# Seam rows of a depthwise convolution: 96 partitions and one channel group per transfer, on GpSimd's queue

## What was changed

The order of the 96 partitions of `seam_x` becomes (channel in group, image, row) in place of (image, row, channel), and that of the 48 partitions of `seam_u` becomes (row, image, channel) as the constants `seams` and `seam_taps` are laid out anew. A load then fills all 96 partitions for one group and one cut (48 transfers of 96 KB as before), and a store empties 24 partitions for one group, cut and row (96 transfers of 24 KB in place of 24 of 96 KB). GpSimd issues both: the loads of groups 0 and 1 at the start, those of group g + 2 when group g's seams have been computed, and then group g's stores once the image stores of its six channels have landed. PE waits for its own group's loads, by two semaphores that alternate.

```diff
--- before.py
+++ after.py
@@ -40,8 +40,8 @@
             shifts[w * P + (r * GS + c)[ok], t, w * P + pos[ok]] = 1.0
 
     rows = np.stack([np.tile(np.eye(64, k=1 - dy), (2, 1)) for dy in range(3)], axis=1).astype(np.float32)
-    seams = np.stack([np.kron(np.eye(B), np.kron(np.eye(4, k=1 - dy)[:, 1:3], np.eye(SEAM))) for dy in range(3)],
-                     axis=1).astype(np.float32)
+    seams = np.stack([np.einsum("ij,kl,rs->ikrslj", np.eye(SEAM), np.eye(B), np.eye(4, k=1 - dy)[:, 1:3]
+                                ).reshape(SEAM * B * 4, 2 * B * SEAM) for dy in range(3)], axis=1).astype(np.float32)
     group = np.kron(np.eye(C // 3), np.ones((3, 3))).astype(np.float32) / np.float32(3)
     centre = (np.eye(C) - 1.0 / C).astype(np.float32)
     mean = np.full((C, C), 1.0 / C, np.float32)
@@ -1192,15 +1192,12 @@
         seam_x = k.sb("v_seam_x", [KS, NS, CUTS, W + 2])
         seam_u = k.sb("v_seam_u", [MS, NS, CUTS, W])
         pc = [k.ps(f"v_pc{i}", [128, 2, W]) for i in range(2 * GROUPS)]
-        consts, zeroed, built, banded, made, acted, seam_in, seam_built, seam_made, seam_acted, seam_out = (
-            k.sem("v_" + n) for n in ("consts", "zeroed", "built", "banded", "made", "acted", "seam_in",
-                                      "seam_built", "seam_made", "seam_acted", "seam_out"))
+        consts, zeroed, built, banded, made, acted, seam_built, seam_made, seam_acted, seam_out = (
+            k.sem("v_" + n) for n in ("consts", "zeroed", "built", "banded", "made", "acted", "seam_built",
+                                      "seam_made", "seam_acted", "seam_out"))
+        seam_in = [k.sem(f"v_seam_in{g}") for g in range(2)]
         x_in = [k.sem(f"v_x_in{s}") for s in range(SLOTS)]
         u_out = [k.sem(f"v_u_out{s}") for s in range(SLOTS)]
-        def by_group(rows_of):
-
-            return rows_of.rearrange("(g c) b h w -> c g b h w", c=SEAM)
-
         with nc.Block() as block:
             @block.sync
             def _(sp):
@@ -1237,23 +1234,30 @@
 
                 for s in range(SLOTS):
                     sp.wait_ge(u_out[s], (C // SLOTS + 1) * (16 * B))
-                sp.wait_ge(seam_acted, len(CUT_PARTS) * NS)
-                for b in range(B):
-                    for r in range(2):
-                        for cut in range(CUTS):
-                            first = (b * 2 + r) * SEAM
-                            sp.dma_start(by_group(u)[:, :, b, 63 + 64 * cut + r, :],
-                                         seam_u[first:first + SEAM, :, cut, :]).then_inc(seam_out, 16)
-                sp.wait_ge(seam_out, 16 * 2 * CUTS * B)
 
             @block.gpsimd
             def _(pool):
-                for b in range(B):
-                    for r in range(4):
-                        for cut in range(CUTS):
-                            first = (b * 4 + r) * SEAM
-                            pool.dma_start(seam_x[first:first + SEAM, :, cut, 1:W + 1],
-                                           by_group(xc)[:, :, b, 62 + 64 * cut + r, :]).then_inc(seam_in, 16)
+                def load(g):
+                    for cut in range(CUTS):
+                        first = 62 + 64 * cut
+                        pool.dma_start(seam_x[:, g, cut, 1:W + 1],
+                                       xc[g * SEAM:(g + 1) * SEAM, :, first:first + 4, :]).then_inc(seam_in[g % 2], 16)
+
+                load(0)
+                load(1)
+                for g in range(NS):
+
+                    pool.wait_ge(seam_acted, len(CUT_PARTS) * (g + 1))
+                    if g + 2 < NS:
+                        load(g + 2)
+                    for s in range(SLOTS):
+                        pool.wait_ge(u_out[s], (2 * g + 3) * (16 * B))
+                    for cut in range(CUTS):
+                        for r in range(2):
+                            pool.dma_start(u[g * SEAM:(g + 1) * SEAM, :, 63 + 64 * cut + r, :].rearrange(
+                                               "c b w -> b c w"),
+                                           seam_u[r * B * SEAM:(r + 1) * B * SEAM, g, cut, :]).then_inc(seam_out, 16)
+                pool.wait_ge(seam_out, 16 * 2 * CUTS * NS)
 
             @block.vector
             def _(dve):
@@ -1302,8 +1306,7 @@
                 def seam(i):
 
                     pe.wait_ge(seam_built, 3 * (i + 1))
-                    if i == 0:
-                        pe.wait_ge(seam_in, 16 * 4 * CUTS * B)
+                    pe.wait_ge(seam_in[i % 2], 16 * CUTS * (i // 2 + 1))
                     pe.wait_ge(acted, (i + 1) * (STEPS * GROUPS) + GROUPS)
                     for part, (first, end) in enumerate(CUT_PARTS):
                         for dx in range(3):
@@ -1913,7 +1916,7 @@
         scale_w=col(a["L1_conv_scale_w"]), conv_w=f(a["L1_conv_conv_w"].reshape(C * 9)), conv_b=f(a["L1_conv_conv_b"]))
 
     cw, cbias = a["L1_conv_conv_w"].reshape(C // SEAM, SEAM, 9), a["L1_conv_conv_b"].reshape(C // SEAM, SEAM)
-    out.update(seam_taps=f(np.tile(cw.transpose(1, 0, 2), (4 * B, 1, 1))), seam_cb=f(np.tile(cbias.T, (2 * B, 1))))
+    out.update(seam_taps=f(np.repeat(cw.transpose(1, 0, 2), 4 * B, axis=0)), seam_cb=f(np.tile(cbias.T, (2 * B, 1))))
     out.update(scan_weights(a))
     out.update(unit_constants())
     return {"in_" + n: v for n, v in out.items()}
```

## The computation

```python
xz = jnp.einsum('oc,bchw->bohw', in_proj_w, x)
xc, z = (xz[:, :C], xz[:, C:])
xc = lax.conv_general_dilated(xc, conv_w, (1, 1), 'SAME',
        dimension_numbers=('NCHW', 'OIHW', 'NCHW'), feature_group_count=C) + conv_b[None, :, None, None]
u = silu(xc).reshape(B, C, L)
...  # scans over L in both directions read u
```

## Baseline

| what | before |
|---|---|
| median of 3 runs | 10865.41 us (10850.8 to 10865.84) |
| profiled execution: its own time / span of the trace | 10854.96 us / 10853.2 us |
| PE busy | 9240.9 us (85%) |
| DVE busy | 6901.5 us (64%) |
| ACT busy | 5893.1 us (54%) |
| POOL busy | 3286.6 us (30%) |
| DMA, mean over the span | 2432.58 MB, 224 GB/s |
| seam loads `v_seam_x<-mid_xc`, POOL queue | x48, 96.0 KB, 47.5 us from issue to landing (median) |
| seam stores `mid_u<-v_seam_u`, SP queue | x24, 96.0 KB |
| image loads `v_xi<-mid_xc`, SP queue | x192, 512.0 KB, 6.2 us |
| image stores `mid_u<-v_uo`, SP queue | x384, 256.0 KB, 5.1 us |

### One profiled run, no edit

The page is one execution under the profiler, slowest core; times in us unless marked ns, Lnnn a source line. Parts: engine busy times, 40 slices in busy tenths (PEclk is TensorE's granted clock), DMA queues, the critical chain, the costliest instruction groups (busy, mean ns, idle before and its releaser), DMA issues. The chain is left out here.

```text
span 10853.2 us, 144998 instructions
## 1 busy us (share of the span) xinstructions
PE 9240.9 (85%) x45698; PEld 4897.3 (45%) x45698; DVE 6901.5 (64%) x7457; ACT 5893.1 (54%) x7578; POOL 3286.6 (30%) x2004
## 2 busy tenths in 40 slices
PE   7357888888688888888899968699998999899999
PEld 2024666666577777777533323233332333333333
DVE  9996343434566666666533323299998999755555
ACT  7324444444455555555333323388886777655555
POOL 0000000000233333332000010077776777644444
PEclk8678787878799999989999989899999999999999
DMA  6613666665777777777699999845556777799999
GB/s 170 171 35 87 169 177 171 174 174 158 224 240 238 249 243 246 236 249 238 197 337 333 326 225 311 252 170 177 176 174 221 264 265 264 228 290 277 277 277 275
DMA packets 995022, 2432.58 MB, mean 224 GB/s; under 512 B 461186, under 2 KB 660898, under 8 KB 834978
## 3 DMA queue, kind: packets, MB, share of 16 engines
q1 hardware_dynamic: 525986, 1919.91, 57.5%
q0 software_dynamic: 73472, 407.44, 11.5%
q10 hardware_dynamic: 395264, 100.67, 4.2%
HBM read 1519.41 MB, written 908.33 MB: 224 GB/s over the span
## 5 line engine op out<-in xcount | busy, mean ns | idle before, releaser
L1606 POOL TENSOR_TENSOR s_db<-s_dl,s_ui 128x1024 f32<-128x1024 f32 x384 | 909.8, 2369 | 825.3 <-DVE s_dl L1644 825.3
L1600 POOL TENSOR_TENSOR s_acc<-s_yt,s_acc 128x1024 f32<-128x1024 f32 x384 | 908.3, 2365 | 503.0 <-DVE s_yt L1639 257.8
L1633 DVE TENSOR_TENSOR_SCAN s_hs<-s_da,s_hs,s_p_b 128x1024 f32<-128x1024 f32 x384 | 901.0, 2346 | 39.9
L1814 POOL TENSOR_TENSOR o_gt<-o_tn,o_zi 96x1024 f32<-96x1024 f32 x256 | 601.9, 2351 | 840.9 <-DVE o_tn L1797 840.9
L1494 PE MATMUL s_p_c<-s_xd,s_pick 128*128 128x512 f32 x1536 | 753.4, 613 | 16.1
L1494 PE MATMUL s_p_d<-s_xd,s_wdt 128*128 128x512 f32 x1536 | 736.6, 602 | 7.5 <-DVE s_dl L1644 5.8
L783 PE MATMUL d_p_o<-d_at,d_vt 128*96 128x128 f32 x4096 | 563.8, 297 | 192.9 <-DVE d_pr L943 178.2
L1144 DVE TENSOR_SCALAR p_xo<-p_px,p_bcur 96x1024 f32<-96x1024 f32 x256 | 327.7, 1280 | 577.8 <-PE p_pz L1114 566.4
L1795 DVE TENSOR_TENSOR o_tn<-o_p_y,o_rs 96x1024 f32<-96x1024 f32 x256 | 312.5, 1221 | 583.4 <-ACT o_rs L1771 583.4
L1330 PE MATMUL v_pc<-v_xi,v_band 64*64 64x512 f32 x4608 | 522.8, 604 | 163.7 <-issue 108.6
L515 PE MATMUL l_pt<-w_ident,l_xn 96*128 96x96 f32 x2048 | 388.1, 366 | 293.1 <-ACT l_xt L404 236.7
(11 more groups left out here) (176 smaller groups left out, 20018.1 us busy)
## 6 DMA issues: line engine op xcount, KB each, us to landing
s_ui<-mid_u SPq DMA_DIRECT2D x384, 512.0 KB, 4.2
a_x<-in_x SPq DMA_DIRECT2D x128, 768.0 KB, 5.2
l_xr<-in_x SPq DMA_DIRECT2D x128, 768.0 KB, 7.4
mid_xg<-l_xn ACTq DMA_DIRECT2D x128, 768.0 KB, 7.3
mid_part<-l_xr POOLq DMA_DIRECT2D x128, 768.0 KB, 7.1
d_pr<-mid_part SPq DMA_DIRECT2D x128, 768.0 KB, 5.5
d_xw<-in_x SPq DMA_DIRECT2D x128, 768.0 KB, 5.3
mid_x<-d_pr SPq DMA_DIRECT2D x128, 768.0 KB, 4.5
```

The source lines that it names most:

```text
L1600: nc.gpsimd.tensor_tensor(to, yt[:, g, :], to, ALU.add).then_inc(added, 1)
L1606: nc.gpsimd.tensor_tensor(db[:, m, :], dl[:, m, :], ui[:, ss, gg, :], ALU.mult).then_inc(gained, 1)
L1633: nc.vector.tensor_tensor_scan(hs[:, m % 4, r], da[:, m % 2, r], p_b[:, r], hs[:, (m + 1) % 4, last:last + 1], ALU.mult, ALU.add).then_inc ...
L1814: nc.gpsimd.tensor_tensor(gt[:, kk % 4, :], tn[:, kk % 2, :], zi[:, slot(kk), half(kk)], ALU.mult).then_inc(gated, 1)
```

## A guess before measuring

The prediction took TensorE and the DMA engines together to bound the image convolution's middle, and seam transfers its ends. Head 68 plus tail 45 less middle 8 gave 105 us saved: 10,760 us, between 10,735 and 10,790.

## Measured

The edit saved 1.0% of the run time.

The kernel takes 10748.12 us (median of 4 runs, 10733.58 to 10754.38) against 10858.10 us before: ratio 0.9895, 95% interval 0.988 to 0.9909, that is 99 to 130 us less. Forecast were 10,760 us, between 10,735 and 10,790.

The account below looks back on a forecast made before the run.

Parts of the forecast that it names:

- The head gains 65 to 70 us: Start of the image convolution: three later PE waits (55.7 us) go, plus about 12 us of the first.
- the three waits behind the first channel: Head of the image convolution: PE's waits of 24.66, 18.78 and 12.22 us before the next three channels, expected to go.
- The first wait: Head of the image convolution: PE's 43.46 us wait loses about 12 us, keeping the constants and one tile.
- The tail gains 45 us, 15 stay: End of the image convolution: of ScalarE's 60.30 us idle, last image stores, six small stores, landing and barrier stay.
- The middle costs 8 us, between 0 and 20 by bytes: Middle of the image convolution: 6.3 MB of seam rows cost 20 us if DMA sets the pace, nothing if PE does.
- Slower, if 2.04 us is the price of any seam store: Middle of the image convolution: 90 stores cost 184 us against 113 saved, kernel about 10,936 us; chance of slower 0.02.
- the 68 in the sum: Head of the image convolution: the gain in us entered in the sum, from the range 65 to 70.

## Afterwards

### Why the prediction was right, and where its sum was off

The main cause: in the kernel before, all seam rows stood in two bunches of transfers that touch six partitions each, one at the start of the image convolution and one at its end, and such a bunch moved at about 45 GB/s. With the change this stage took 682.8 us in place of 801.8. Below, its head runs to the first seam product, its tail from the last one to the next stage, and its middle lies between. The 24 stores at the stage's end went at 45 GB/s with a DMA share of 0.30, 49.02 us in which no engine computed. The 48 loads at its start brought 4.74 MB in the first 109 us, 43 GB/s, with all DMA engines showing as busy, so that image tiles queued behind them. These 4.74 MB held the engines for about 1,020 us in sum (58.5% of 16 engines over 109 us), and 309 us when the same loads filled 96 partitions. This page of the kernel before, cut to 6,241 to 6,350 us (queue: packets, MB, share of 16 engines), shows it, with the issues below (count, KB each, median us to landing):

```profile
q0 software_dynamic: 3814, 4.74, 58.5%
q1 hardware_dynamic: 4842, 4.81, 53.4%
...
v_xi<-mid_xc SPq DMA_DIRECT2D x10, 512.0 KB, 53.0
v_seam_x<-mid_xc POOLq DMA_DIRECT2D x48, 96.0 KB, 47.5
```

An image load took 53.0 us there and 6.2 us over the whole stage. With the same bunches in 96 and 24 partitions, and the timing of before, the kernel took 10740.87 us; with six partitions and the transfers cut to 12 KB and paced through the stage, 10761.74 us; with both remedies, as the change has it, 10748.12 us. Either remedy is enough, and the two do not add up; whether the pacing or the smaller transfers did it in the second run was not tested. DRAM rows 2 KB apart in place of 256 KB or more changed nothing that can be told (stage 799.0 us against 801.8).

On the number of engines the Trainium skill says, in "DMA: Bandwidth & Descriptors", under "Why a DMA increments its semaphore by 16 and not by 1", that a transfer gets the largest number of engines up to 16 that divides the outermost dimension of both sides, so 6 for six partitions and 12 for 24. The tails agree: shares of 0.30 and 0.69 are 4.8 and 11.0 engines, and beside its 1 KB packets the trace has 144 packets under 512 B for the 24 stores from six partitions and 288 for those from 24, that is 6 and 12 to a store. On the crowd it says, in "SBUF — State Buffer", under "Door 1: The DMA port swizzle", that DMA bandwidth depends on how many of 16 ports the partitions reach, four neighbouring partitions sharing one. Taken for transfers that follow each other in a queue, which is argued here and not shown, a run of the kernel before in another loop order agrees in its direction: with neighbours in the queue in other partitions the rate rose from 45 to 63 GB/s at the tail and from 93 to 147 at the head.

The steps of the forecast, one by one:

- *The head gains 65 to 70 us.* It gained 84.4. That the three waits behind the first channel (55.7 us) would go was right. The first wait was mis-sized: it lost 21.7 us, not 12, as it fell from 43.46 to 21.77 us. And a term was missing: the same 288 matmuls of the first six channels ran in 33.83 us in place of 40.86, 7.0 us less. The granted clock explains it (0.5 is the 1.2 GHz level, 1.0 is 2.4 GHz). Before, PE stopped ahead of each of its four stretches of 7.86, 6.96, 7.74 and 18.30 us, and their mean clocks were 0.68, 0.77, 0.69 and 0.85; after, it ran through at 0.92. Time by clock comes to 31.6 us before and 31.1 us after, so the work was the same. 55.7 + 21.7 + 7.0 = 84.4.
- *The tail gains 45 us, 15 stay.* Right: ScalarE's idle time at the stage's end fell from 60.30 to 12.62 us, 47.7 less.
- *The middle costs 8 us, between 0 and 20 by bytes.* It cost 13.1 us, and bytes were the wrong measure. With the loads moved alone (4.1 MB of the 6.3) the middle lost about 1 us; with the stores too (2.2 MB), 13.1. Single traces without seam rows in the middle differ by up to 6.7 us, so these sizes are rough. In the trace with the stores, ScalarE waits 33.2 us in 13 places for image stores to free an output slot, against 6.4 us in 2 with the loads alone; that this wait makes up the loss is not shown. This loss eats what moving the transfers saves beyond spreading them: with all loads at the start and all stores at the end, but in 96 and 24 partitions, the middle was 17.4 us shorter, the head 11.4 and the tail 11.2 us longer.
- *Slower, if 2.04 us is the price of any seam store.* It is not: a store of 24 KB issues in 0.58 us on GpSimd, and a store of 96 KB from 24 partitions in 15.60 / 24 = 0.65 us on SyncE. On SyncE's queue the same 24 stores of 96 KB took 2.04 us each in the order of before, 1.39 with neighbours in other partitions and 0.65 from 24 partitions, so the 2.04 us belonged to the bunch on six partitions and not to any store.

So 84 + 48 - 13 = 119 us in this stage against 105 forecast; the median fell by 110 us, inside the range. The mechanism at both ends was right, but that the total came this near was partly luck: the head gained 16 us more than the 68 in the sum and the tail 3 more, the middle cost 5 more, and the kernel's median fell by less than this stage did in its one trace.

### What to carry to other kernels

When transfers touch few partitions, work out megabytes over the rate that such a bunch shows in the trace (here about 45 GB/s from or into the same six) and ask whether anything waits for the end of the bunch, or queues behind it. Changing the layout so that each transfer fills many partitions removed the loss here, and so did pacing smaller transfers; after one, the other was worth little, and moving small stores into a stretch with a DMA share of 1.00 cost about what it saved. Where the trace shows long waits between matmuls, count the clock as well: closing the gaps here also shortened the work between them, by 7.0 us of 40.86.

### What the runs showed of the hardware that was not expected

- A bunch of transfers can show all DMA engines busy (share 1.12) while they move 93 GB/s, and slow the transfers of another queue nearly ninefold (6.2 to 53.0 us to landing). The share alone doesn't tell such a stretch from the middle of the stage, at 1.00 and 309 GB/s; the GB/s beside it does. The same 4.7 MB of loads held the engines for about 1,020 us in sum into the same six partitions, and for 309 us into 96.
- The order in which equal transfers are issued matters by itself: with neighbours in the queue 24 and 12 partitions apart in place of in the same six, the stage was 62.2 us shorter in the fastest of six runs, and the kernel's median fell by 51 us.
- 2.2 MB of seam stores in small transfers cost the middle of the stage about 12 us, 4.1 MB of loads about 1 us, by single traces that differ by up to 6.7 us without either.
